# Gated bias of a mixture of experts: one stacked fp32r matmul per tile of tokens

### What is the reference?

```python
x = x + jnp.tanh(g_xattn[0]) * _L0_xattn_ref(_layernorm(x), ctx_1024, ctx_1024, wq, bq, wk, bk, wv, bv, wo, bo)
x = x + jnp.tanh(g_ffn[0]) * _L0_ffn_ref(_layernorm(x), Wr, br, W1, b1, W2, b2)

def _L0_ffn_ref(x, Wr, br, W1, b1, W2, b2):    # E = 8 experts, D = 256, F = 1024
    logits = xt @ Wr + br
    gates = entmax_bisect(logits)               # alpha 1.5
    gates = jnp.where(gates > THRESH, gates, 0.0)
    h = jax.nn.relu(jnp.einsum('td,edf->etf', xt, W1) + b1[:, None, :])
    y = jnp.einsum('etf,efd->etd', h, W2) + b2[:, None, :]
    out = jnp.einsum('etd,te->td', y, gates)
```

### What was edited?

b2 is loaded three times into a zeroed buffer, at rows 0, 32 and 64. GpSimd makes fp32r copies of it: high, low, high. VectorE gets two more gate steps, which write the gates as high, high, low (32 columns each). Turned by an fp32r matmul against the identity, they are 96 rows, and one fp32r matmul with contraction 96 for each tile of tokens gives hi*hi + hi*lo + lo*hi. The steps of the gates become 24, and GATES_AT 19.

```diff
--- before.py
+++ after.py
@@ -113,7 +113,9 @@
         wr_raw = buf(es, "wr_raw", [128, KT, E])
         wr_hi = buf(es, "wr_hi", [128, KT, E], f32r)
         wr_lo = buf(es, "wr_lo", [128, KT, E], f32r)
-        b2_sb = buf(es, "b2_sb", [E, D])
+        GB = 32
+        b2_parts = buf(es, "b2_parts", [3 * GB, D], f32r)
+        g_parts = buf(es, "g_parts", [128, ST, 3 * GB], f32r)
         v_sb = buf(es, "v_sb", [128, TN, H, VC])
         aT_hi = buf(es, "aT_hi", [128, KT, S], f32r)
         aT_lo = buf(es, "aT_lo", [128, KT, S], f32r)
@@ -130,6 +132,7 @@
         br_half = buf(es, "br_half", [128, E])
         tau, total = [buf(es, n, [128, ST, 1]) for n in ("tau", "total")]
         gT = rec[0:E, :]
+        b2_raw = rec[0:3 * GB, 0:D]
 
 
         early = ExitStack()
@@ -163,6 +166,7 @@
         att.close()
         w1.append([buf(es, "w1_hi1", [128, KT, F], f32r), buf(es, "w1_lo1", [128, KT, F], f32r)])
         w2.append([buf(es, "w2_hi1", [128, FT, D], f32r), buf(es, "w2_lo1", [128, FT, D], f32r)])
+        gT_parts = buf(es, "gT_parts", [3 * GB, S], f32r)
         y_keep = [buf(es, f"y_keep{e}", [128, ST, D]) for e in range(NKEEP)]
         r_sb = [buf(es, f"r_sb{i}", [128, S]) for i in range(HR)]
         h_hi = [buf(es, f"h_hi{i}", [128, S], f32r) for i in range(HR)]
@@ -319,9 +323,9 @@
 
         WARM_START, WARM_KEYS, WARM_COPY, WARM_TURN, WARM_NORM, WARM_SPLIT = 78, 12, 2, 4, 26, 4
         ROUTE_AT = 5
-        GATE_STEPS = 22
+        GATE_STEPS = 24
         ROOT_STEP = 11
-        GATES_AT = 18
+        GATES_AT = 19
 
 
         ADD_AT = {max(GATES_AT + 5 + e, 0 if e < NKEEP else (e + 1) * FT + LAG + 1): e for e in range(E - 1)}
@@ -392,7 +396,9 @@
                 load_chunk(3)
                 eng.dma_start(rows_b[:, :], rows.broadcast_to([128, NROWS])).then_inc(S_("late_in"), 16)
                 eng.dma_start(wr_raw[:, :, :].rearrange("p k n -> p (k n)"), Wr).then_inc(S_("late_in"), 16)
-                eng.dma_start(b2_sb[:, :], b2).then_inc(S_("late_in"), 16)
+                eng.wait_ge(S_("parts_zero"), 2)
+                for n in range(3):
+                    eng.dma_start(b2_raw[GB * n:GB * n + E, :], b2).then_inc(S_("b2_in"), 16)
                 load_w("o", wo)
 
                 def first_k(c, parts):
@@ -450,6 +456,9 @@
                     eng.memset(size_r[:, :, k:k + 1].rearrange("p i e -> p (i e)"), 1.0 / (k + 1))\
                        .then_inc(S_("gate_consts"), 1)
                 eng.memset(mpad[:, :, :, :].bitcast(fp32), 0.0).then_inc(S_("mpad_zero"), 1)
+                eng.memset(b2_raw[:, :], 0.0).then_inc(S_("parts_zero"), 1)
+                eng.memset(g_parts[:, :, :].rearrange("p i e -> p (i e)").bitcast(fp32), 0.0)\
+                   .then_inc(S_("parts_zero"), 1)
                 eng.memset(v_sb[:, :, :, DK:VC].rearrange("p n h c -> p (n h c)"), 1.0).then_inc(S_("v_init"), 1)
 
                 def set_rows(g):
@@ -484,6 +493,13 @@
                 for g in range(2, NG):
                     set_rows(g)
                 weight_lo("o")
+                eng.wait_ge(S_("b2_in"), 48)
+                eng.tensor_copy(b2_parts[:, :], b2_raw[:, :]).then_inc(S_("b2_hi"), 1)
+                eng.wait_ge(S_("b2_hi"), 1)
+                low = slice(GB, GB + E)
+                eng.tensor_tensor(b2_parts[low, :], b2_raw[low, :], b2_parts[low, :].bitcast(fp32), ALU.subtract)\
+                   .then_inc(S_("b2_split"), 1)
+                eng.wait_ge(S_("b2_split"), 1)
 
                 def expert_lo(e, q):
                     dst, raw, hi = lo_piece(e, q)
@@ -562,7 +578,7 @@
                 for c in range(1, NCH):
                     evacuate(("k", 1, c))
                 weight_hi("o")
-                eng.wait_ge(S_("late_in"), 48)
+                eng.wait_ge(S_("late_in"), 32)
                 eng.activation(tg[:, :], rows_b[:, GX:GX + 2], ACT.Tanh).then_inc(S_("tanh_made"), 1)
                 eng.activation(wr_hi[:, :, :], wr_raw[:, :, :], ACT.Copy).then_inc(S_("wr_hi"), 1)
                 for n in range(2, 5):
@@ -756,6 +772,8 @@
 
                 def divide(k):
                     item = ("fold", k)
+                    if k == 0:
+                        eng.wait_ge(S_("b2_split"), 1)
                     rows = slice(0, HG * DK * len(folded(k)))
                     eng.wait_ge(S_("sums_made"), k + 1)
                     sums, values = sums_and_values(item, S)
@@ -941,6 +959,16 @@
                     eng.wait_ge(step, 21)
                     eng.tensor_scalar(gate[:, :, :], gate[:, :, :], tg[:, 1:2], None, ALU.mult).then_inc(step, 1)
                     yield
+                    eng.wait_ge(step, 22)
+                    eng.wait_ge(S_("parts_zero"), 2)
+                    eng.tensor_copy(g_parts[:, :, :].rearrange("p i (b e) -> p i b e", b=3)[:, :, 0:2, 0:E],
+                                    gate[:, :, :].rearrange("p i (b e) -> p i b e", b=1)
+                                    .broadcast_to([128, ST, 2, E])).then_inc(step, 1)
+                    yield
+                    eng.wait_ge(step, 23)
+                    eng.tensor_tensor(g_parts[:, :, 2 * GB:2 * GB + E], gate[:, :, :],
+                                      g_parts[:, :, 0:E].bitcast(fp32), ALU.subtract).then_inc(step, 1)
+                    yield
 
                 gates_in_steps = gate_steps()
 
@@ -950,7 +978,7 @@
 
                 def copy_gates():
                     eng.wait_ge(S_("gates_turned"), 1)
-                    eng.tensor_copy(gT[:, :], bank[1][0:E, 0:S]).then_inc(S_("gT_made"), 1)
+                    eng.tensor_copy(gT_parts[:, :], bank[1][0:3 * GB, 0:S]).then_inc(S_("gT_made"), 1)
 
                 def bias_rows():
                     eng.wait_ge(S_("bias_made"), 1)
@@ -1315,13 +1343,16 @@
                 def turn_gates():
                     eng.wait_ge(S_("gate_step"), GATE_STEPS)
                     for i in range(ST):
-                        last = eng.transpose(bank[1][0:E, 128 * i:128 * i + 128], gate[:, i, :], ident[:, :])
+                        last = eng.matmul(bank[1][0:3 * GB, 128 * i:128 * i + 128], g_parts[:, i, :], ident_r[:, :],
+                                          start=(i == 0), stop=True, skip_group_check=True)
                     last.then_inc(S_("gates_turned"), 1)
 
                 def gated_bias():
                     eng.wait_ge(S_("gT_made"), 1)
+                    eng.wait_ge(S_("b2_split"), 1)
                     for i in range(ST):
-                        last = eng.matmul(bank[0][:, D * i:D * i + D], gT[:, 128 * i:128 * i + 128], b2_sb[:, :],
+                        last = eng.matmul(bank[0][:, D * i:D * i + D], gT_parts[:, 128 * i:128 * i + 128],
+                                          b2_parts[:, :],
                                           start=(i == 0), stop=True, skip_group_check=True)
                     last.then_inc(S_("bias_made"), 1)
```

### What did one profiled run look like?

The page is one execution under the profiler, slowest core; times in us unless marked ns, Lnnn a source line. Parts: engine busy times, 40 slices in busy tenths (PEclk is TensorE's granted clock), DMA queues, the critical chain, the costliest instruction groups (busy, mean ns, idle before and its releaser), DMA issues.

```text
span 210.8 us, 4871 instructions; the slowest of 8 cores (210.4 to 210.8 us)
## 1 busy us (share of the span) xinstructions
PE 204.4 (97%) x1882; PEld 163.1 (77%) x1882; DVE 165.6 (79%) x329; ACT 149.2 (71%) x311; POOL 37.7 (18%) x57
## 2 busy tenths in 40 slices
PE   8999998999999999999999999999999999999993
PEld 8998876445554545544479999998999999999993
DVE  2596898889999899976854889887898788978552
ACT  2464425888889999898803978985888888888440
POOL 8127970000002350517001003100000000000000
PEclk9999999999999999999999999999999999999999
DMA  6973375739920006004100066655156655000001
GB/s 139 268 231 122 120 296 225 297 129 260 317 98 3 0 3 199 5 0 131 72 0 3 0 205 201 199 199 196 44 188 202 199 190 188 0 3 0 0 3 50
DMA packets 7079, 26.27 MB, mean 125 GB/s; under 512 B 1384, under 2 KB 3312, under 8 KB 5008
## 3 DMA queue, kind: packets, MB, share of 16 engines
q1 hardware_dynamic: 7056, 25.96, 37.8%
HBM read 19.98 MB, written 0.26 MB: 96 GB/s over the span
## 4 chain that ended last, share of the span: by engine, by line
PE 90%; ACT 5%; DVE 3%; issue 1%; DVEq 0%
PE psum L1274 22%; PE psum L1294 21%; PE psum L1197 13%; PE psum L1011 9%; PE psum L1073 7%; PE psum L1184 7%; PE psum L1004 5%; ACT prob L593 3%; DVE mx L721 1%; PE psum L1088 1%; ACT o_sb L583 1%; PE psum L1141 1%; PE psum L1103 1%; DVE divided L784 1%; PE psum L1324 1%
## 5 line engine op out<-in xcount | busy, mean ns | idle before, releaser
L721 DVE TENSOR_REDUCE mx<-psum 128x2 f32<-128x800 f32 (+2 forms) x64 | 61.5, 990 | 7.2 <-PE psum L1073 6.7
L593 ACT ACTIVATE prob<-psum 128x512 f32<-128x512 f32 (+1 forms) x112 | 57.3, 570 | 10.1 <-PE psum L1184 7.7
L838 DVE TENSOR_TENSOR w_lo<-w_raw,w_hi 128x512 fp32r<-128x512 f32 x56 | 38.5, 688 | 11.8 <-ACT w_hi L577 11.7
L577 ACT ACTIVATE w_hi<-w_raw 128x512 fp32r<-128x512 f32 x64 | 40.4, 631 | 0.0
L1294 PE MATMUL psum<-w_hi,h_hi 128*128 128x256 f32 x128 | 36.1, 282 | 0.0
L1294 PE MATMUL psum<-w_hi,h_lo 128*128 128x256 f32 x128 | 35.9, 281 | 0.0
L1294 PE MATMUL psum<-w_lo,h_hi 128*128 128x256 f32 x128 | 35.8, 280 | 0.0
L1197 PE MATMUL psum<-prob,v_sb 128*17 128x256 f32 (+1 forms) x416 | 35.1, 385 | 0.5
L1274 PE MATMUL psum<-xT_hi,w_hi 128*128 128x256 f32 x128 | 33.2, 281 | 0.0
L628 ACT ACTIVATE r_sb<-psum,cols_c 128x256 f32<-128x256 f32 x64 | 30.3, 473 | 4.2 <-PE psum L1274 3.0
L1274 PE MATMUL psum<-xT_hi,w_lo 128*128 128x256 f32 x128 | 32.9, 280 | 0.0
(11 more groups left out here) (166 smaller groups left out, 272.7 us busy)
## 6 DMA issues: line engine op xcount, KB each, us to landing
w_raw<-in_W SPq DMA_DIRECT2D x16, 1024.0 KB, 5.3
k_st<-kp_hi SPq DMA_DIRECT2D x14, 200.2 KB, 2.3
k_st<-kp_lo SPq DMA_DIRECT2D x7, 200.2 KB, 2.3
ctx_raw<-in_ctxT SPq DMA_DIRECT2D x2, 400.0 KB, 7.9
q_st<-qp_hi SPq DMA_DIRECT2D x4, 128.0 KB, 2.2
ctx_raw<-in_ctxT SPq DMA_DIRECT2D x1, 402.0 KB, 6.1
ctx_raw<-in_ctxT SPq DMA_DIRECT2D x1, 399.0 KB, 9.3
k_st<-kp_hi SPq DMA_DIRECT2D x6, 50.0 KB, 1.9
```

Of the source, the lines that this page charges most:

```text
L577: eng.activation(dst, raw, ACT.Copy).then_inc(S_("we_hi"), 1)
L593: eng.activation(prob[gs % PR][0:r, 0:len(tiles), h, :], score_bank(gs, h)[0:r, 0:S * len(tiles)] .rearrange("p (n s) -> p n s", s=S), ACT ...
L721: eng.tensor_reduce(mx2[:, g % 2, st, :, c], slot_of(item).rearrange("p (h t) -> p h t", h=HG)[:, :, 0:real_width(c)], AX.X, ALU.max).then ...
L838: eng.tensor_tensor(dst, raw, hi.bitcast(fp32), ALU.subtract).then_inc(S_("we_lo"), 1)
```

### How fast was the old version?

| | before |
|---|---|
| median of 3 runs | 212.77 us (212.71 to 212.84) |
| span of the profiled execution (slowest core) | 210.8 us |
| granted TensorE clock | 1.00 |
| TensorE busy | 204.4 us (97%) |
| VectorE busy | 165.6 us (79%) |
| ScalarE busy | 149.2 us (71%) |
| GpSimd busy | 37.7 us (18%) |
| chain that ended last | TensorE 90%, ScalarE 5%, VectorE 3%, issue 1% |
| VectorE idle ahead of the low parts of the expert weights (L838) | 11.8 us, 11.7 of it until ScalarE's high part |

### What did the forecast say?

TensorE's gapless queue in the expert stage was taken to set the end, so time removed there counts in full: 212.77 - 1.01 (bias) + 0.1 = 211.86, say 211.85 us, range 211.3 to 212.55 us.

### Did it help?

Run time went up by 0.86%.

The changed kernel takes 214.55 us (median, 214.41 to 214.86) against 212.79 us: a ratio of 1.0086, with an interval of 1.0074 to 1.0099. It is 1.76 us slower, where 0.9 us faster was forecast.

What follows compares the result with a forecast made beforehand.

Steps and rivals of the forecast that it cites:

- The bias falls from 1.25 to 0.24 us, saving 1.01 us: Expert stage, TensorE: two fp32 bias matmuls cost 1.25 us; as fp32r they take 0.24 us, saving 1.01 us.
- Turning the gates costs the same: TensorE, gates turned against the identity: 0.13 us before; new fp32r matmuls of 128 columns take 0.12 us together, no difference.
- GpSimd's memsets at the start fit into its idle time: GpSimd ahead of rstd: two memsets, at most 0.31 us each, where it sat idle 0.60 us.
- Two more DMA issues end long before the keys are stacked: Two more small DMA issues end long before the keys are ready to be stacked; no size given.
- The first addition of an expert comes one tile later, still three tiles ahead of its reader: Expert stage: an expert's first addition moves one tile later, still three tiles ahead of its reader; additions lie off the path.
- The 11.8 us of idle time: VectorE, ahead of the weights' low parts: 11.8 us idle, against some 0.3 us for two tiny gate steps over two tiles.
- Splitting b2 comes when GpSimd is mostly idle: GpSimd's split of b2, near 30 us, comes when that engine is mostly idle; no separate cost given.
- The way to the other side, that the split coincides with VectorE's maxima and costs some 1.5 us: Attention stage, near 30 us: split slows or delays VectorE's maxima, losing some 1.5 us, ending at 213.3 us; slower 0.08.
- All side effects together, 0.1 us: Whole kernel: the 0.1 us added in the sum 212.77 - 1.01 + 0.1 = 211.86 us.

### Why was the prediction wrong?

The forecast was 211.85 us (0.9 us faster); the kernel took 214.55 us, 1.76 us slower than before. The main cause is not in the matmuls that the change is about but in two operations that it moved or added elsewhere. The addition of the second expert's output to x_sb, one tile (1.41 us) later, makes TensorE wait 1.2 us and costs the kernel 1.1 to 1.5 us. GpSimd's split of b2, near 31 us and next to VectorE's split of the first maxima, costs 1.3 to 1.7 us: it holds VectorE up, and on some cores the TensorE clock then falls. With the additions back at their old tiles, the split 11 us later and all else of the change kept, the kernel took 211.93 us.

- *The bias falls from 1.25 to 0.24 us, saving 1.01 us.* Right. TensorE's starts show exactly 0.24 us for the two fp32r matmuls, and with the two side effects removed the expert stage is 0.9 us shorter (92.0 against 92.9 us) and the kernel 0.85 us faster (ratio 0.9965, 0.9953 to 0.9978). That is also the forecast's sum, 211.93 against 211.85 us.
- *Turning the gates costs the same.* Right: 0.14 us against 0.13.
- *GpSimd's memsets at the start fit into its idle time.* Right: they took 0.31 and 0.26 us busy, the idle time before rstd shrank from 0.60 to 0.17 us, and rstd started at 5.59 instead of 5.58 us.
- *Two more DMA issues end long before the keys are stacked.* Right: the last issue ahead of them ended near 9.1 us, the first key issue came at 11.94 us.
- *The first addition of an expert comes one tile later, still three tiles ahead of its reader.* This is the first step that failed. It looked at the first expert, whose output had been copied to SBUF, and counted tiles. The second one's output stays in its PSUM bank, and expert 3 writes there: in the kernel before, that addition ended at 153.66 us and TensorE came to the bank at 153.86 us, 0.2 us later, where a tile is 1.41 us. The kernel before with these additions one tile later, and nothing else, took 214.18 us against 212.70 us for the kernel before measured beside it; the changed kernel with them at their old tiles took 213.25 us, 1.30 less. The 11.8 us of idle time that VectorE has over the whole stage said nothing of it: the wait was not for capacity.
- *Splitting b2 comes when GpSimd is mostly idle.* This is the second. GpSimd was free, but its subtraction of 0.72 us held the small VectorE operation that started beside it (0.17 us became 0.57 to 0.67 us on seven cores, 0.40 on one), in a place where TensorE waits for VectorE. The kernel before with the split alone took 214.44 against 212.70 us. The changed kernel with the split 11 us later took 213.04 us, 1.51 less.
- *The way to the other side, that the split coincides with VectorE's maxima and costs some 1.5 us.* The coincidence and the size came true, yet a slower kernel was given less than one chance in ten, and the size came true by another mechanism. What was held was not the long maxima, which read PSUM (0.99 us for the one that ran beside GpSimd's cast of b2, as in the kernel before), but one of the two operations on 4 elements behind them. And the hold itself is only 0.39 us: the other 1.12 us is the clock. Where TensorE's idle time before the turn was filled with 16 small matmuls, and VectorE still held, the kernel took 213.43 us and no core's clock fell.
- *All side effects together, 0.1 us.* This is the term of the forecast's sum that was mis-sized; no row stood behind it. They measured 214.55 - 211.93 = 2.62 us.

The sum by these runs, each effect with the other one removed: -0.85 (bias) + 1.11 (213.04 - 211.93, addition) + 1.32 (213.25 - 211.93, split and clock) = 1.58 us, of the measured 1.76. The 0.18 us between them is within the spread of the runs (212.62 to 213.36 us for the kernel with the split moved) and is not explained.

The Trainium skill, page "SBUF — State Buffer", section "Who interferes with whom", says that a VectorE instruction with two SBUF inputs contends with a GpSimd instruction that reads SBUF, that casts can contend as well when their operands allow a mode with both ports, and that whoever comes first keeps the port pair for its whole instruction. By that rule both small operations could be held until GpSimd's subtraction was done, and the reductions from PSUM could not; the trace agrees: 0.02 to 0.04 us lie between the end of the subtraction and that of the held operation on all eight cores, and the reduction from PSUM beside GpSimd's cast kept its 0.99 us.

What the granted clock did (1.00 until the idle time of 1.0 us, then 0.50) is in line with a statement of the Trainium skill, page "TensorE: Matmul & The Clock Gate", section "What's actually happening": the clock is set by how busy the array has been recently, at 1.2 or 2.4 GHz.

Left open: why the clock fell on two to five cores of an execution and not on the others, at an idle time of about 1.0 us on nearly each; and why it fell on one core in 2 of 30 executions of the kernel before, which took 214.23 and 214.47 us.

### What carries over to other kernels?

When a change moves an operation by one step of a software pipeline, find for each instance of it who waits for its result and by how much it was early in the trace of before: here 0.2 us, far less than a step of 1.41 us, and the average idle time of its engine (11.8 us) hid it. Before putting work on an idle GpSimd, look at what VectorE does at that time: an SBUF operation of 0.17 us held to 0.67 us is dear where TensorE waits for it. When a change that is right in its main part comes out slower, take its side effects off one at a time and together; here that gave the 0.85 us back.

### What did the runs show of the hardware?

- A small VectorE operation between SBUF buffers that started while GpSimd subtracted ended 0.02 to 0.04 us after GpSimd did, on all 32 cores of four profiled executions (0.17 us became 0.38 to 0.74 us). VectorE's reductions from PSUM beside GpSimd's cast of b2 and its longer subtraction of wo kept their 0.98 to 0.99 us.
- GpSimd's subtraction took 0.72 to 0.76 us for 8 x 256 and 1.3 us for 128 x 512: 32 times the elements in 1.8 times the time. The few rows of b2's low part did not make it short.
- With TensorE's idle time grown from 0.53 to 1.0 us, and 0.4 us more idle soon behind it, the granted clock fell from 1.00 to 0.50 (2.4 to 1.2 GHz) for some 3.5 us on some cores. It cost 1.3 to 1.4 us on such a core, three times the delay that set it off.
- The contraction did not set the time: an fp32r matmul of 256 columns took 0.12 us from start to start with 96 rows as with 128, while two plain fp32 matmuls with 8 rows took 1.05 us.
